# An expert stage's setup and both its ends rebuilt, and a class stage with ScalarE's order changed and four output buffers

## The chip, the cores and the metric

The kernel runs on one core of one Trainium2 chip. The time is that of one launch, in device microseconds (us), as the median of several executions. One further execution is recorded by the hardware profiler, and all rows below come from it. The engines are PE (TensorE), DVE (VectorE), ACT (ScalarE), POOL (GpSimd) and SP (SyncE, which here only issues transfers).

## The reference

The input `x` has 128 samples of 64 tokens with 256 features, in fp32. Four layers follow one another:

```python
# layer 0: sample n uses expert e = itok_B_0_7[n] (8 experts)
h = gelu(x @ Wi[e] + bi[e]); x = layernorm(x + h @ Wo[e] + bo[e]) * gamma[e] + beta[e]
# layer 1: attention block with a condition, mask and bias per sample
scale, shift = split(silu(sin_emb(timestep)) @ W_ada + b_ada)
x = layernorm(x) * (1 + scale) + shift
p = softmax(where(mask, -inf, q @ k.T / 4 + bias)); x = x + (p @ v) @ Wo + bo
x = x + gelu2((layernorm(x) * g2 + beta2) @ W1 + b1) @ W2 + b2
# layer 2: two bases from Gram-Schmidt on U and V (256 x 32), one gate per sample
x = x + strength * ((x @ basis) @ basis.T[:, :32] @ resp_w.T + resp_b + safety_bias)
# layer 3: class c = itok_B_0_2[n]; 0 and 1: two matmuls, 2: three, one of them wide
x = layernorm(x + out[c](x)) * gamma + beta
```

## The kernel before

A tile is four samples (`QS`), that is 256 tokens as two pairs of 128 rows (`PAIRS`). The first thing the kernel does is to sort the samples: once by expert for layer 0 and once by class for the last layer. `route(0)` and `route(1)` on PE and DVE work out for each tile the four samples it holds (`src_i`), and for each expert or class the first and last tile (`start_i`, `end_i`). Every tile has one expert. With these inputs there are 34 tiles in the expert stage (the eight experts have 4 or 5 each) and 34 in the class stage (two classes of short tiles with 12 and 10, one of long tiles with 11, and one with no class).

All products run as three passes over fp32 numbers that are split into a high and a low part: high by high, low by high, high by low (`passes`, L356 to L358). ACT makes the high part by a cast, DVE the low part by a subtraction (L1340, `xl`, `hid_l`, `wc_lo`). One first or second product of a tile is 16 blocks of 128x256 in three passes.

**Expert stage.** For tile `g` PE turns `xin` (L627, four transposes), ACT and DVE split it into `xh` and `xl`, PE runs FC1 and FC2 against the expert's weights `wc_hi` and `wc_lo`, and the layer norm follows on DVE, ACT and POOL into `yout`. PE turns tile `g + 1` towards the end of tile `g`. POOL's `xb` adds the bias to `xin` of the tile; only then may SP load the next `xin` into the same buffer. The weights of an expert are four pieces of 128x1024. At a change of expert ACT casts the four pieces (L1016) out of `stage`, DVE computes `wc_lo` of pieces 0 and 1 and POOL (L1785) of pieces 2 and 3. In each tile one step of Gram-Schmidt for layer 2 runs beside it, and one piece (128x192) of the attention's weights is loaded by `piece_in` and split by POOL (L1777, L1779).

SP's list in a tile is `piece_in(g + 1)`, `a_store(g)`, `a_next(g + 1)`. The last reads the four sample numbers, waits for `a_xT` and `a_xb` and issues four loads (L378). Ahead of the loops SP loads what the setup needs, then `xin` of tile 0, the constants of the layers, the whole mask in two transfers (L463), stores the embedding `emb`, and fills seven places of the class stage's input with zeros (L474).

**Attention stage.** 32 steps of one tile each, in a software pipeline. The change leaves its steps as they are, only the lead-in to step 0 (loads, `modulate` into `xm`, the turn of `xm`) is touched.

**Class stage.** `c_short` and its like hold, on each engine, the work of neighbouring tiles in a fixed order. On DVE that is, for a short tile: `xl` of the next tile, `res` of the last one, `hid_l` of this one, statistics (L1353, L1357), `neg_mean` (L1361) and `vare` (L1362), and `yout` (L1693). ACT scales `yout` by `rstd` (L1228), and POOL adds `beta` into one of two buffers of `y_ring` (L1939). `c_store` on SP issues the four stores of a tile (L442). It runs `n_c + 1` times, 35 here, of which the first writes a place that is not read.

## Time and profile before

| | us |
|---|---|
| median of 3 runs | 1697.36 (1697.08 to 1699.44) |
| the profiled execution, its own time | 1700.01 |
| its span, first to last instruction | 1698.2 |
| setup, up to the first pass of tile 0 | 0 to 31.5 |
| expert stage | 31.5 to 505.2 |
| lead-in to the attention | 505.2 to 525.5 |
| attention | 525.5 to 1486.4 |
| class stage | 1486.4 to 1677.6 |
| its last tiles and stores | 1677.6 to 1698.2 |

PE is busy for 91% of the span, DVE 73%, ACT 58%, POOL 54%, and the mean granted clock of PE is 0.965 of full speed. The stages follow one another with little overlap, so a microsecond is won or lost in one stage for whichever engine or queue ends last there. The shares of the whole span say nothing of that; the windows by stage and the waits do.

### The profile page before, as it was taken

What the parts mean: (1) busy time and instruction counts of PE and PEld (TensorE: products, weight loads), DVE (VectorE), ACT (ScalarE), POOL (GpSimd) and SP (SyncE); (2) the same over time, 40 slices, a digit from 0 to 9 for tenths busy, and PEclk for the clock granted to TensorE, in tenths of its full rate; (3) what the DMA queues carried; (4) which work ended last, traced back from release to release, by engine and by line L of the source; (5) the groups of instructions that cost most, each with busy time, mean ns of one, the idle gap of its engine ahead of it and who ended that gap; (6) DMA issues with size and microseconds to landing.
All of it is one profiled execution on the core that took longest, in us unless ns stands there. A gap on an engine that the chain in (4) does not pass through costs nothing.

```text
span 1698.2 us, 48158 instructions
## 1 busy us (share of the span) xinstructions
PE 1547.3 (91%) x15349; PEld 1476.8 (87%) x15350; DVE 1232.4 (73%) x2689; ACT 981.5 (58%) x1891; POOL 911.2 (54%) x824
## 2 busy tenths in 40 slices
PE   4899999999984899999999999999999999688996
PEld 3889989988883899999999999999999998588895
DVE  5577777777764677777777777878787876378765
ACT  3356555555552466666666666666666665355664
POOL 5455565556555465656565656565656562055433
PEclk9899999999995899999999999999999999799997
DMA  8321221222115243434343434343434340134322
GB/s 239 118 97 44 97 95 46 93 93 93 44 53 105 61 79 70 85 69 85 68 85 68 86 68 87 67 87 67 87 66 88 66 82 11 31 99 115 90 64 65
DMA packets 239607, 136.43 MB, mean 80 GB/s; under 512 B 156223, under 2 KB 228185, under 8 KB 239065
## 3 DMA queue, kind: packets, MB, share of 16 engines
q1 hardware_dynamic: 225689, 125.44, 32.1%
q10 hardware_dynamic: 13888, 10.62, 2.4%
q8 instruction: 15, 0.25, 0.1%
q14 instruction: 15, 0.12, 0.0%
HBM read 107.16 MB, written 28.84 MB: 80 GB/s over the span
## 4 chain that ended last, share of the span: by engine, by line
PE 70%; DVE 10%; issue 8%; ACT 3%; POOL 3%; ACTq 2%; SPq 2%; DMA 1%; DVEq 1%; POOLq 0%
PE ps L356 20%; PE ps L357 17%; PE ps L358 17%; PE ps L766 5%; PE ps L627 4%; DVE ht_h L1567 3%; PE ps L740 2%; PE ps L754 2%; DVE ht_l L1340 1%; DVE stats L1353 1%; ACT ps L1180 1%; PE ps L820 1%; POOL rstd L1933 1%; DVE hid_l L1340 1%; ACTq L1191 1%
## 5 line engine op out<-in xcount | busy, mean ns | idle before, releaser
L1340 DVE TENSOR_TENSOR hid_l<-hid,hid_h 128x512 fp32r<-128x512 f32 x264 | 187.2, 712 | 119.7 <-ACT hid_h L1109 80.8
L356 PE MATMUL ps<-xh,wc_hi 128*128 128x256 f32 x720 | 208.3, 289 | 26.9 <-DVE xl L1340 15.6
L356 PE MATMUL ps<-wc_hi,hid_h 128*128 128x256 f32 (+1 forms) x680 | 203.3, 299 | 18.6 <-DVE hid_l L1340 18.6
L358 PE MATMUL ps<-xh,wc_lo 128*128 128x256 f32 x720 | 204.9, 285 | 0.0
L357 PE MATMUL ps<-xl,wc_hi 128*128 128x256 f32 x720 | 204.9, 285 | 0.0
L1737 POOL TENSOR_TENSOR rstd<-vare,minus_half 128x2 f32<-128x2 f32 x99 | 77.8, 786 | 231.9 <-DVE vare L1362 231.9
L357 PE MATMUL ps<-wc_lo,hid_h 128*128 128x256 f32 (+1 forms) x680 | 195.7, 288 | 0.0
L358 PE MATMUL ps<-wc_hi,hid_l 128*128 128x256 f32 (+1 forms) x680 | 195.6, 288 | 0.0
L1021 ACT ACTIVATE hid<-ps,cols 128x256 f32<-128x256 f32 x272 | 114.1, 471 | 136.8 <-PE ps L358 136.8
L1883 POOL TENSOR_TENSOR stage<-stage,amax 128x1024 f32<-128x1024 f32 x64 | 122.1, 1908 | 115.9 <-DVE amax L1529 115.9
L356 PEld LDWEIGHTS ps<-xh,wc_hi 128*128 128x128 f32 x720 | 139.2, 193 | 34.5 <-DVE xl L1340 20.4
L1861 POOL TENSOR_TENSOR stage<-stage,maskf 128x1024 f32<-128x1024 f32 x64 | 164.4, 2589 | 0.3 <-DMA stage<-fside_Bx16xSxS 0.3
L356 PE MATMUL ps<-ht_h,wb_hi 128*128 128x256 f32 x512 | 149.5, 292 | 11.4 <-DVE ht_l L1340 11.4
L356 PEld LDWEIGHTS ps<-wc_hi,hid_h 128*128 128x128 f32 x680 | 133.5, 196 | 27.4 <-DVE hid_l L1340 21.2
L356 PE MATMUL ps<-wb_hi,hid_h 128*128 128x256 f32 x512 | 155.4, 304 | 0.0
L358 PE MATMUL ps<-wb_hi,hid_l 128*128 128x256 f32 x512 | 145.6, 284 | 0.0
L357 PE MATMUL ps<-wb_lo,hid_h 128*128 128x256 f32 x512 | 145.5, 284 | 0.0
L358 PE MATMUL ps<-ht_h,wb_lo 128*128 128x256 f32 x512 | 143.3, 280 | 0.0
L357 PE MATMUL ps<-ht_l,wb_hi 128*128 128x256 f32 x512 | 143.2, 280 | 0.0
L357 PEld LDWEIGHTS ps<-xl,wc_hi 128*128 128x128 f32 x720 | 139.4, 194 | 0.0
L358 PEld LDWEIGHTS ps<-xh,wc_lo 128*128 128x128 f32 x720 | 139.3, 193 | 0.0
L357 PEld LDWEIGHTS ps<-wc_lo,hid_h 128*128 128x128 f32 x680 | 133.8, 197 | 0.0
(276 smaller groups left out, 5119.3 us busy)
## 6 DMA issues: line engine op xcount, KB each, us to landing
stage<-fside_Bx16xSxS SPq DMA_DIRECT2D x124, 256.0 KB, 5.0
ada<-emb_dram SPq DMA_DIRECT2D x124, 128.0 KB, 2.8
xin<-x SPq DMA_DIRECT2D x144, 64.0 KB, 2.1
l_out<-yout SPq DMA_DIRECT2D x35, 256.0 KB, 2.3
out<-stage SPq DMA_DIRECT2D x140, 64.0 KB, 2.0
shared<-l_out ACTq DMA_DIRECT2D x34, 256.0 KB, 2.8
stage<-L_cond_Wi SPq DMA_DIRECT2D x8, 1024.0 KB, 5.0
stage<-L_cond_Wo SPq DMA_DIRECT2D x8, 1024.0 KB, 7.5
```

Source lines behind the costliest of these rows:

```text
L356: pe.matmul(o, lhs[0], rhs[0], start=first, stop=False)
L357: pe.matmul(o, lhs[0], rhs[1], start=False, stop=False)
L358: return pe.matmul(o, lhs[1], rhs[0], start=False, stop=last)
L627: last = pe.transpose(dst[:, c, p * P:(p + 1) * P], src[:, p, c * P:(c + 1) * P], ident)
L740: last = pe.matmul(scores[b2 * S:(b2 + 1) * S, r, n * S:(n + 2) * S] .rearrange("q (h k) -> q h k", h=2), qt[r * 32:(r + 1) * 32, c, t0:t0 ...
L766: last = pe.matmul(pv_ps[p][b2 * S:(b2 + 1) * S, c * 4 + r, :], prob_t[:, p * KC + c, r, b2 * S:(b2 + 1) * S], vblk[:, p, b2, c * 4 + r, : ...
L1021: last = act.activation(hid[:, f, :], ps[:, 1 + f // 2, (f % 2) * TQ:(f % 2 + 1) * TQ], ACT.Gelu, bias=cols[:, bass.ds(e * FC + f, 1)])
L1340: return dve.tensor_tensor(out_t, whole, high.bitcast(F32), ALU.subtract)
L1567: dve.tensor_copy(ht_h[:, :, :], ht[:, :, :]).then_inc(s["b_hth"], 1)
L1737: pool.tensor_tensor(to[:, :], of[:, :], minus_half[:, :], ALU.pow).then_inc(sem_rstd, 1)
L1861: pool.tensor_tensor(v, v, maskf[:, p:p + 1, :].to_broadcast([P, NH, S]), ALU.add)\
L1883: pool.tensor_tensor(v, v, amax[:, p, :].rearrange("q (h o) -> q h o", o=1).to_broadcast([P, NH, S]), ALU.subtract).then_inc(s["b_sub"], 1)
```

## The change

**Setup.** The constants and the weights of expert 0 are loaded from ACT's queue in place of SP's. Both orders are routed in one pass. The four sample numbers of a tile are bytes of one word, so that SP reads one value and shifts it. The whole mask is no longer loaded at once: `piece_in` loads the mask of one tile with each piece. The fills of the class stage's input stand in `fill_c`, ahead of the first piece. PE runs four matmuls on constants ahead of the turn of tile 0. The product of the embedding with `W_ada`, its sine and SiLU move from the setup to the end of the expert stage. DVE alone computes `wc_lo` of all pieces of expert 0.

**Change of expert.** ACT casts pieces 0 and 1 ahead of reading the bounds of the next expert, pieces 2 and 3 behind it. On SP the store of a tile stands ahead of the piece. DVE's `gs_select` moves from the start of a tile behind the first split of `hid`.

**Lead-in to the attention.** DVE applies gain and offset of the last tile and the first `modulate`; small preparations of biases go to POOL.

**Class stage.** ACT's `c_high` (`hid_h`) stands ahead of `c_scale`; `vare` goes to POOL and `neg_mean` is dropped. `y_ring` has four buffers. The stores go in pairs whose members count on two semaphores, and POOL waits for `c_free`, which SP raises when the store before has landed. The number of stores is rounded up to an even one, 36 here.

```diff
-        y_ring = stage[:, :, 0:PAIRS * D]
+        y_ring = stage[:, 0, :].rearrange("p (b n) -> p b n", b=4)
...
-        piece = ada[:, :, :].rearrange("p a d -> p (a d)")[:, 0:PIECE]
+        piece = wc_in[:, 0:PIECE]
...
+        def sources(eng, g):
+
+            src_word = src_bytes[:, :].bitcast(I32)
+            word = eng.value_load(src_word[0:1, bass.ds(g, 1)])
+            return [nc.s_assert_within(eng.compute_val((word >> (8 * q)) & 255), 0, B - 1,
+                                       skip_runtime_bounds_check_because="each byte is a sample's number")
+                    for q in range(QS)]
+
...
-            for b2 in range(2):
-                sp.dma_start(mask8[b2 * S:(b2 + 1) * S, :, :],
-                             inp["mask_Bx1xSxS_bk0"].rearrange("(n b) o q k -> b q (n o) k", b=2)[b2])\
-                    .then_inc(s["mask_in"], 16)
-
-            sp.wait_ge(s["emb_done"], 1)
-            sp.dma_start(emb_dram, emb).then_inc(s["emb_out"], 16)
-
-
-            sp.wait_ge(s["route_ready"], 2)
-            ends = [sp.value_load(end_i[0:1, 1, c:c + 1], min_val=1, max_val=C_TILES) for c in range(CLS)]
-            for q in [n - 1 for n in ends] + [ends[-1] + j for j in range(3)]:
-                sp.dma_start(l2_out[bass.ds(q * QS, QS)].rearrange("(a b) s d -> (b s) a d", b=2),
-                             cst[:, 0:PAIRS * D].rearrange("p (a d) -> p a d", a=PAIRS)).then_inc(s["c_filled"], 16)
+            sp.dma_start(w_ada[:, :, :], inp["L1_cond_W_ada"].rearrange("(c p) n -> p c n", p=P)).then_inc(s["ada_w_in"], 16)
+            sp.dma_start(b_ada, inp["L1_cond_b_ada"].partition_broadcast(P)).then_inc(s["ada_w_in"], 16)
+
+            def fill_c():
+                ends = [sp.value_load(end_i[0:1, 1, c:c + 1], min_val=1, max_val=C_TILES) for c in range(CLS)]
+                for q in [n - 1 for n in ends] + [ends[-1] + j for j in range(3)]:
+                    sp.dma_start(l2_out[bass.ds(q * QS, QS)].rearrange("(a b) s d -> (b s) a d", b=2),
+                                 cst[:, 0:PAIRS * D].rearrange("p (a d) -> p a d", a=PAIRS)).then_inc(s["c_filled"], 16)
+
             def piece_in(g):
                 n = sp.value_load(piece_i[0:1, 0, bass.ds(g, 1)], min_val=0, max_val=NQ - 1)
                 sp.wait_ge(s["b_w_lo"], g)
                 sp.dma_start(piece, inp["wb"][:, bass.ds(n * PIECE, PIECE)]).then_inc(s["b_w_in"], 16)
+                sp.wait_ge(s["mask_in"], g * 32)
+                for b2 in range(2):
+                    sp.dma_start(mask8[b2 * S:(b2 + 1) * S, bass.ds(n * PAIRS, PAIRS), :],
+                                 inp["mask_Bx1xSxS_bk0"][bass.ds(n * QS, QS)].rearrange("(a b) o q k -> b q (a o) k", b=2)[b2])\
+                        .then_inc(s["mask_in"], 16)
 
             def a_weights(e):
...
             def a_tiles(e):
                 g0, g1 = bounds(sp, 0, e)
                 with sp.Fori(g0, g1) as g:
+                    a_store(g)
                     piece_in(g + 1)
-                    a_store(g)
                     a_next(g + 1)
 
             sp.wait_ge(s["route_ready"], 3)
+            fill_c()
+            sp.wait_ge(s["wrap_ready"], 1)
             piece_in(0)
             a_next(0)
             with sp.Fori(0, E - 1) as e:
...
-            def c_store(j):
+            def c_store(j, sem_out):
 
                 dst_word = dst_bytes[:, :, :].rearrange("p g q -> p (g q)").bitcast(I32)
                 word = sp.value_load(dst_word[0:1, bass.ds(j, 1)])
                 dst = [nc.s_assert_within(sp.compute_val((word >> (8 * q)) & 255), 0, ROWS - 1,
                                           skip_runtime_bounds_check_because="each byte is a row of the output")
                        for q in range(QS)]
-                sp.wait_ge(s["c_out"], apart(sp, j * (16 * QS) + 3 * (16 * QS)))
                 sp.wait_ge(s["c_y"], j + 3)
                 sp.wait_ge(s["const_in"], 16)
-                store_quad(dst, ring(y_ring, (j + 1) % 2), out, s["c_out"])
+                store_quad(dst, ring(y_ring, (j + 1) % 4), out, sem_out)
...
-            with sp.Fori(0, n_c) as j:
-                c_store(j)
-            c_store(n_c)
+            n_two = sp.snap((n_c + 2) // 2)
+            with sp.Fori(0, n_two) as t:
+                t = nc.s_assert_within(t, 0, (C_TILES + 2) // 2 - 1,
+                                       skip_runtime_bounds_check_because="t is below half the number of stores")
+                c_store(t * 2, s["c_out_even"])
+                sp.wait_ge(s["c_out_odd"], apart(sp, t * (16 * QS) + 16 * QS))
+                sp.sem_inc(s["c_free"], 1)
+                c_store(t * 2 + 1, s["c_out_odd"])
+                sp.wait_ge(s["c_out_even"], apart(sp, t * (16 * QS) + 16 * QS))
+                sp.sem_inc(s["c_free"], 1)
...
-            route(1)
-            pe.wait_ge(s["route_ready"], 2)
+            pe.wait_ge(s["turned"], 4)
+            for c in range(4):
+                pe.matmul(bank(7), ident, cst[:, 0:512], start=True, stop=True)
             a_turn(0)
-
-
-            pe.wait_ge(s["setup_act"], 3)
-            for c in range(KC):
-                last = pe.matmul(bank(6), wrap[:, c, :], w_ada[:, c, :], start=(c == 0), stop=(c == KC - 1))
...
+            act.dma_start(cst[:, :], const).then_inc(s["const_in"], 16)
+            act.wait_ge(s["time_in"], 16)
+            act.dma_start(stage[:, 0, :].rearrange("p (k n) -> p k n", k=KC),
+                          inp["L0_cond_Wi"][0].rearrange("(k p) n -> p k n", p=P)).then_inc(s["a_w_in"], 16)
+            act.dma_start(stage[:, 1, :].rearrange("p (k n) -> p k n", k=FC),
+                          inp["L0_cond_Wo"][0].rearrange("(k p) n -> p k n", p=P)).then_inc(s["a_wo_in"], 16)
+
+            def cast_weight(e, n, first):
+                act.wait_ge(s["a_w_in" if n < 2 else "a_wo_in"], e * 16 + 16)
+                if n == 2 and first is not None:
+                    act.wait_ge(s["a_fc2"], first)
+                hi, _, staged = w_piece(n)
+                act.activation(hi, staged, ACT.Copy).then_inc(s["a_w_hi" if n < 2 else "a_w_mid"], 1)
+
+            cast_weight(0, 0, None)
+            cast_weight(0, 1, None)
             act.wait_ge(s["setup_ps"], 1)
...
+            with act.Fori(0, E - 1) as e:
+                a_tiles(e)
+                cast_weight(e + 1, 0, None)
+                cast_weight(e + 1, 1, None)
+                act.wait_ge(s["const_in"], 16)
+                g0, _ = bounds(act, 0, e + 1)
+                cast_weight(e + 1, 2, g0)
+                cast_weight(e + 1, 3, g0)
+            a_tiles(E - 1)
+            act.wait_ge(s["wrap_ready"], 1)
+            act.activation(wrap, wrap, ACT.Sin).then_inc(s["setup_act"], 1)
+            act.wait_ge(s["setup_act"], 2)
...
-                c_scale(g - 2)
                 act.wait_ge(s["c_gelu"], g + 2)
                 c_high(g)
...
             def a_tile(g):
-                dve.wait_ge(s["gs_step"], g + 1)
-                gs_select(g)
                 finish("a", g, xb[:, :, :], 1e-12)
...
+                        dve.wait_ge(s["gs_step"], g + 1)
+                        gs_select(g)
...
             dve.memset(bank(5), 0.0).then_inc(s["blank_ps"], 1)
+            a_weight(0, 1)
             a_xlo(0)
-            a_weight(0, 0)
-            a_weight(0, 1)
-            dve.wait_ge(s["setup_ps"], 4)
-            then(dve.tensor_tensor(emb, bank(6), b_ada, ALU.add))
-            dve.tensor_scalar(emb[:, 0:D], emb[:, 0:D], 1.0, None, ALU.add).then_inc(s["emb_done"], 1)
+            for n in (2, 3):
...
-                layer_stats(res, s["c_stat"], 2 * g + 4, s["c_var"], 1e-5)
+                for p in range(PAIRS):
+                    last = dve.bn_stats(stats[:, p, :], res[:, p, :])
+                last.then_inc(s["c_stat"], 1)
+                dve.wait_ge(s["c_stat"], apart(dve, g + 2))
+                for p in range(PAIRS):
+                    last = dve.bn_aggr(mv[:, p, :], stats[:, p, :])
+                last.then_inc(s["c_var"], 1)
                 dve.wait_ge(s["c_scaled"], g + 2)
...
+            with pool.Fori(0, E - 1) as e:
+                a_tiles(e)
+                a_weight_lo(e + 1, 2)
+                a_weight_lo(e + 1, 3)
...
+                pool.tensor_scalar(vare[:, :], mv[:, :, 1], 1e-5, None, ALU.add).then_inc(s["c_vare"], 1)
+                pool.wait_ge(s["c_vare"], apart(pool, g + 2))
...
-                pool.wait_ge(s["c_out"], apart(pool, (g + 3) * (16 * QS)))
-                pool.tensor_tensor(ring(y_ring, (g + 2) % 2), yscaled[:, :, :], row("L3_cond_beta"), ALU.add)\
+                pool.wait_ge(s["c_free"], apart(pool, g + 3))
+                pool.tensor_tensor(ring(y_ring, (g + 2) % 4), yscaled[:, :, :], row("L3_cond_beta"), ALU.add)\
...
+            pool.sem_inc(s["c_free"], 4)
+            pool.sem_inc(s["c_out_odd"], 16 * QS)
...
+            pool.wait_ge(s["c_y"], apart(pool, g1 + 3))
+            pool.sem_inc(s["c_y"], 1)
...
```

ACT at the end of an expert's last tile, before the change. The names are `wc_hi` for the high parts of the weights, `stage` for where they were loaded; ISA rows are register work and waits.

```order
L1017 COMPARE_AND_BRANCH
L1009 REGISTER_ALU
L1009 COMPARE_AND_BRANCH
```

Behind these rows the loop comes round to its head:

```order
L398 TENSOR_LOAD start_i
L398 ISA x2
L399 REGISTER_ALU
L399 TENSOR_LOAD end_i
L399 ISA x2
L1011 ISA
L1016 ACTIVATE wc_hi<-stage 128x2x512 [waits a_w_in]
L1016 ACTIVATE wc_hi<-stage 128x2x512
L1016 ACTIVATE wc_hi<-stage 128x1024 [waits a_fc2]
L1016 ACTIVATE wc_hi<-stage 128x1024
```

The same place after the change:

```order
L1039 COMPARE_AND_BRANCH
L1000 ISA
L1004 ACTIVATE wc_hi<-stage 128x2x512 [waits a_w_in] x2
L408 ISA [waits const_in]
L408 TENSOR_LOAD start_i
L408 ISA x2
L409 REGISTER_ALU
L409 TENSOR_LOAD end_i
L409 ISA x2
L1004 ACTIVATE wc_hi<-stage 128x1024 [waits a_fc2,a_wo_in]
L1004 ACTIVATE wc_hi<-stage 128x1024 [waits a_wo_in]
```

The two reads of bounds stood ahead of all four casts and stand between the second and the third now.

SP within a tile of the expert stage, before (`src_i` are the sample numbers, read four times one after the other, of which two reads are shown):

```order
L477 TENSOR_LOAD piece_i
L477 ISA x2
L479 ISA [waits b_w_lo]
L479 DMA ada<-wb 128x192
L454 ISA [waits a_y]
L454 DMA l_out<-yout 128x2x256
L373 ISA
L373 TENSOR_LOAD src_i
L373 ISA x3
...
L378 ISA [waits a_xb,a_xT]
L378 DMA xin<-x 64x256
```

And after:

```order
L457 ISA [waits a_y]
L457 DMA l_out<-yout 128x2x256
L475 ISA
L475 TENSOR_LOAD piece_i
L477 DMA wc_in<-wb 128x192
L480 ISA [waits mask_in]
L480 DMA mask<-mask_Bx1xSxS_bk 64x2x64
L381 TENSOR_LOAD src_bytes
L382 REGISTER_ALU x7
L388 ISA [waits a_xb,a_xT]
L388 DMA xin<-x 64x256
```

The store went ahead of the piece, two mask loads came in behind it (one is shown), and one read with seven shifts took the place of four reads.

ACT in a short tile of the class stage, before (`ps` with `cols` is the activation, `xh` and `hid_h` are high parts, `xm` is the scaled output):

```order
L1180 ACTIVATE ps<-ps,cols 128x256 [waits c_fc1,c_split]
L1180 ACTIVATE ps<-ps,cols 128x256
L1174 REGISTER_ALU
L1175 ACTIVATE xh<-ps 128x512 [waits c_xT]
L1228 ACTIVATE xm<-yout,rstd 128x256 [waits c_y,c_centred,c_rstd]
L1228 ACTIVATE xm<-yout,rstd 128x256
L1186 ACTIVATE hid_h<-ps 128x512 [waits c_out_ps,c_gelu]
```

And after:

```order
L1214 ACTIVATE ps<-ps,cols 128x256 [waits c_fc1,c_split]
L1214 ACTIVATE ps<-ps,cols 128x256
L1208 REGISTER_ALU
L1209 ACTIVATE xh<-ps 128x512 [waits c_xT]
L1220 ACTIVATE hid_h<-ps 128x512 [waits c_out_ps,c_gelu]
L1262 ACTIVATE xm<-yout,rstd 128x256 [waits c_y,c_centred,c_rstd]
L1262 ACTIVATE xm<-yout,rstd 128x256
```

The high part of `hid` moved ahead of the scaling.

## Rows read from the trace of the kernel before

**Rows 1.** Windows: stretch, us, busy PE, PEld, DVE, ACT, POOL; clock, DMA, GB/s
```profile
56.97:505.20 448.23, 423.59 (x3368) 408.18 (x3366) 340.20 (x772) 255.24 (x556) 254.55 (x278) 0.98 0.23 75
...
1492.80:1587.00 94.20, 79.89 (x633) 75.64 (x631) 82.23 (x232) 56.74 (x126) 54.70 (x63) 1.00 0.40 110
```

**Rows 2.** Waits of PE, 57 to 505.2 us: in total, times, longest
```profile
PE ps L356 <- DVE hid_l L1340: 13.6, 7, 2.4
PE ps L356 <- DVE wc_lo L1340: 10.7, 7, 1.7
PE ps L627 <- DMA xin<-x: 0.2, 1, 0.2
```

**Rows 3.** Timeline, setup and tile 0: start, us, engine, line, operation [idle before]
```profile
18.79 13.47 SPq L463 DMA_DIRECT2D mask<-mask_Bx1xSxS_bk  x2
...
27.31 3.78 PE L663 MATMUL ps<-ada,hid 128*128 128x512 f32 x4 [1.64 <-ACT hid L991]
31.52 0.46 PE L356 MATMUL ps<-xh,wc_hi 128*128 128x256 f32 x1 [0.42 <-DVE wc_lo L1340]
...
38.60 5.20 SPq L474 DMA_DIRECT2D l_out<-cst  x7
...
47.81 2.55 SPq L378 DMA_DIRECT2D xin<-x  x4
...
52.00 1.12 PE L627 MATMUL ps<-cst,xin 128*128 128x128 f32 x4 [6.25 <-DMA xin<-x]
...
56.97 0.28 PE L356 MATMUL ps<-xh,wc_hi 128*128 128x256 f32 x1
```

**Rows 4.** Timeline, the first change of expert
```profile
93.72 3.90 ACT L1016 ACTIVATE wc_hi<-stage 128x1024 fp32r<-128x1024 f32 x4 [1.18 <-issue]
...
96.81 5.38 POOL L1785 TENSOR_TENSOR wc_lo<-stage,wc_hi 128x1024 fp32r<-128x1024 f32 x2 [1.46 <-ACT wc_hi L1016]
...
102.16 1.26 POOL L1765 TENSOR_TENSOR xb<-xin,shared 128x512 f32<-128x512 f32 x1
...
103.65 2.48 SPq L378 DMA_DIRECT2D xin<-x  x4
...
108.03 0.60 PE L627 MATMUL ps<-cst,xin 128*128 128x128 f32 x4
...
111.34 0.28 PE L356 MATMUL ps<-xh,wc_hi 128*128 128x256 f32 x1
```

**Rows 5.** Timeline, a steady tile of the expert stage
```profile
69.48 0.28 PE L356 MATMUL ps<-xh,wc_hi 128*128 128x256 f32 x1
...
70.47 0.35 SPq L479 DMA_DIRECT2D ada<-wb  x1
...
74.60 2.48 SPq L378 DMA_DIRECT2D xin<-x  x4
...
78.69 0.66 PE L627 MATMUL ps<-cst,xin 128*128 128x128 f32 x4
...
82.06 0.28 PE L356 MATMUL ps<-xh,wc_hi 128*128 128x256 f32 x1
```

**Rows 6.** Timeline, lead-in to the attention
```profile
522.79 1.26 POOL L1867 TENSOR_TENSOR xm<-xm,ada 128x512 f32<-128x512 f32 x1 [0.67 <-DVE xm L1486]
...
525.54 1.09 PE L627 MATMUL ps<-cst,xm 128*128 128x128 f32 x4 [6.52 <-POOL xm L1869]
```

**Rows 7.** Timeline of DVE, one short tile of the class stage
```profile
1536.04 0.68 DVE L1340 TENSOR_TENSOR xl<-ps,xh 128x512 fp32r<-128x512 f32 x1
...
1537.74 0.69 DVE L1340 TENSOR_TENSOR hid_l<-ps,hid_h 128x512 fp32r<-128x512 f32 x1 [0.42 <-ACT hid_h L1186]
...
1539.48 0.17 DVE L1361 TENSOR_SCALAR neg_mean<-mv 128x2 f32<-128x2 f32 x1
...
1540.41 0.68 DVE L1340 TENSOR_TENSOR xl<-ps,xh 128x512 fp32r<-128x512 f32 x1
```

**Rows 8.** Timeline of SP's queue, two stores in the class stage
```profile
1533.41 2.63 SPq L442 DMA_DIRECT2D out<-stage  x4
...
1537.99 2.63 SPq L442 DMA_DIRECT2D out<-stage  x4
```

315 lines of the change are left out of this document (166 added, 149 removed).

## The prediction

> **What bounds the kernel now.** I read the windows first [rows 1]. In the expert stage behind its first tile (56.97 to 505.20 us) PE is busy 423.59 of 448.23 us: the stage goes at PE's pace. In the stretch of short class tiles (1492.80 to 1587.00) DVE is the fullest, 82.23 of 94.20 us, ahead of PE's 79.89, and the clock shows 1.00. PE does 633 matmuls there and a short tile has 30 (24 of the three passes, 4 turns and 2 with the rows of the output), so the stretch holds 21 tiles of 4.48 us.
>
> Then I read what PE waits for between 57 and 505 us [rows 2]: 13.6 us on `hid_l` and 10.7 us on `wc_lo`, seven times each, 24.3 us together. Seven is the number of changes of expert. A steady tile takes 82.06 - 69.48 = 12.58 us [rows 5]; 33 tiles of that are 415.1 us, so 33.1 of the 448.23 us are more than the pace, 4.7 us for each change of expert. The rest beyond the 24.3 us is time at less than full clock (0.98 in the window [rows 1]) and small change.
>
> Third, the timeline of the setup [rows 3]. PE's first pass of tile 0 starts at 31.52, its first pass of tile 1 only at 56.97, 25.45 us later where a tile takes 12.58. Between them PE waited 6.25 us for `xin` of tile 1, at 52.00. That load was issued from 47.81 to 50.36, behind two mask loads whose issue alone held SP from 18.79 for 13.47 us and seven fills from 38.60 for 5.20 us. So the start of the stage is bound by SP's list of issues, and not by anything PE or the weights do.
>
> **The start of the expert stage.** In the changed kernel SP has, where the masks' issue began at 18.79, the loads of `W_ada` and `b_ada`, some 1 us; it waits for the routing of both orders, which is now one pass; then four loads of values and the seven fills (5.20 us), then one piece of weights with two small mask loads, one word, and `xin` of tile 1 (2.55 us). I let the routing be ready at 21, the values be read at 22.5, the fills end at 28, the piece and masks at 30.5 (an estimate, below), the word at 32, and the issue end at about 34.5. At a change of expert the turn starts 1.9 us after the issue's end (106.13 to 108.03), and the first pass 3.31 us after the turn [rows 4]. That gives a turn at 36.5 and the first pass of tile 1 at 39.8 instead of 56.97: **17.2 us less**. Tile 0 must have started by 39.8 - 12.6 = 27.2. At present it starts at 31.52 behind matmuls on `ada` that hold PE for 3.78 us [rows 3] and have left this place; with them alone gone it would be 27.7, and the second routing is gone from its path too. The four warming matmuls that are new cost at most twice 3.78 us (four of the same width beside two, since those 3.78 us are four records of two), and they stand ahead of the turn of tile 0, which waits for its own load anyway. The ends: 19 us, if SP's list is 2 us quicker, and 10 us, if `xin` of tile 1 lands 7 us later than I say (the fills, 1.8 MB, and the weights are under way at the same time, or `xb` of tile 0, for which that load waits, is held up by the rows of constants).
>
> **The changes of expert.** The change fills both waits of [rows 2] on paper: ScalarE's casts of pieces 0 and 1 now stand ahead of the reading of bounds, before which it idled 1.18 us at 93.72 [rows 4], and the selection of DVE no longer stands ahead of the expert's splits. So I expect the waits on `wc_lo` and `hid_l` to shrink. But what is late next? The turn of the tile after starts at 108.03 [rows 4], and it needs `xin`, issued from 103.65 to 106.13. The issue waits for POOL's `xb` (102.16, 1.26 us), which stands behind POOL's `wc_lo` of pieces 2 and 3 (96.81, 5.38 us), which wait for ScalarE's third cast. Since the bounds are now read between the second and the third cast, the third one does not start earlier than before. So the chain third cast, `wc_lo`, `xb`, `xin`, turn, first pass at 111.34 keeps its time, and what PE gains ahead of it becomes a wait for `xin`. One change of expert waits 0.2 us for it already. I take 0.4 us a time, **3 us** for seven. The ends are -2 (the bounds now delay the third cast by their 1.18 us, less what its predecessors gain) and +10 (PE's later work of the tile, which it can take ahead of the turn, uses the time).
>
> The Trainium skill, "SBUF — State Buffer", section "Who interferes with whom", says that a DVE instruction with two inputs in SBUF and a GpSimd instruction that reads SBUF block each other; DVE's `wc_lo` has two such inputs. By that rule POOL's pair of 5.38 us [rows 4] would shed some of its time once DVE's pieces come earlier, and with a tenth off, the seven changes give 3.5 us in place of 3.
>
> Each tile now also issues two mask loads ahead of `xin`. In a steady tile SP issues the piece at 70.47 and `xin` at 74.60, and the turn at 78.69 follows the landing closely [rows 5]. But the 3.8 us between the end of the one (70.82) and the other are the store's issue and, for the most part, four reads of a sample's number, of which one word with shifts is left, and the store now stands ahead of the piece, in a time in which SP idles. That frees about 3 us for the masks. The old two, 4,096 rows of 64 bytes each, took 6.7 us apiece [rows 3]; a new one has 128 such rows, so I price it as an ordinary issue: four of `xin` take 2.48 us, that is 0.6 us each, and some 1.1 to 1.2 us the pair. The cost is nothing, with some 2 us of cover left.
>
> **From the expert stage to the attention.** The first turn of the attention waited 6.52 us until 525.54 [rows 6] and starts right behind two additions of POOL, 1.26 us each. DVE now does them, in about 0.69 us each by its own operation of that size [rows 7], and `m_lo` of 0.69 comes behind them instead of ahead: 1.1 + 0.7 = 1.8 us. The matmuls on `ada`, their activations and the table changes now stand in this stretch and could take it back. I take **1.5 us**, between 0 and 3. The attention stage itself is not touched.
>
> **The short class tiles.** DVE is the bound. In its row it waits 0.42 us for `hid_h` once in a tile and computes `neg_mean` (0.17) and `vare` [rows 7], about 0.15 us for both as I estimate, since such small ones start before the one ahead has ended. The change puts ScalarE's `hid_h` ahead of the scaling, takes `neg_mean` out and gives `vare` to POOL. From 4.48 us that leaves 3.91; the tile shown here takes 1540.41 - 1536.04 = 4.37 us, which leaves 3.80. PE's busy time is 79.89/21 = 3.80 a tile, so it goes no lower. I take 3.85: 0.63 us less, for some 21 tiles 13.2 us. The stores: SP now takes 1537.99 - 1533.41 = 4.58 us for one, 2.63 of it issue [rows 8]. With one semaphore it waits for the landing of the store just issued; with two that alternate, for the one before. I estimate 4.25 us (bounds 2.63 and 4.58). That is 0.4 us more than a tile, 8.8 us over 22 tiles, and the two more buffers of `yout` take up two stores, 8.5 us. I take 1.7 us off for the rest and for the ends of the stretch: **11.5 us**, between 3 (store-paced: 4.58 down to 4.35 only) and 13.
>
> **The end.** The loop of stores now runs in pairs, 36 instead of 35, all at the end of which SP is the last to work. One more is 4.25 us; the last real one comes 0.6 us earlier by the shorter chain of DVE. **3.6 us more**, between 2.6 (issue alone) and 4.6.
>
> Sum: 17.2 + 3 + 1.5 + 11.5 - 3.6 = 29.6 us. The profiled execution took 1700.0 us (span 1698.2), so 1670.4; the median of the runs is 1697.4, 2.6 lower, which gives **1668 us**.
>
> **Rivals.** (1) The start gains less: `xin` of tile 1 lands late in the crowd of transfers, 10 instead of 17 us: 1675. (2) The stores still pace the short tiles: SP stays near 4.4 us, the gain there is 3 to 6: 1675. For it speaks that SP has 4.58 already; against it the buffers. (3) The changes of expert lose their waits wholly, because PE has enough work of its own ahead of that turn: 24.3 us of [rows 2] in place of 3, so 21 more: 1647. Against it speaks the chain of [rows 4]. (4) Slower: the small mask loads. If a pair costs SP more than the 3 us, every tile waits for the rest. To eat 29.6 us over 33 tiles it takes 0.9 us each, so a pair of 4 us, 2 us a load: for it speaks that the old ones cost 6.7 us each, against it their 32 times more rows. At 5 us a pair it would be 1668 + 33 x 2 = 1734. The Trainium skill, "DMA: Bandwidth & Descriptors", section "Specifications", says that transfers under 512 bytes stay below line rate; rows of 64 bytes are such, and with that the landing, but not the issue, would grow. (5) No change: the start's time is not bound by SP but by the weights of expert 0, and the rest cancels: 1697.
>
> **How the numbers follow.** The forecast has 0.50, rival 1 0.17, rival 2 0.15, rival 3 0.11, rival 4 0.04, rival 5 0.03. The range is 1650 to 1684: below, part of rival 3; above, rivals 1 and 2 together (7 + 7 us) and a little. It leaves out most of rival 3, and rivals 4 and 5. A difference of 0.2% (3.4 us) is about what a measurement of this kernel can tell from none. Faster by more than that: 0.93; within it: 0.03; slower: 0.04.
>
> **What the profile after would show.** Right: the first pass of tile 1 near 40 us; waits of PE in the expert stage that name `xin` at the seven changes of expert in place of `wc_lo` and `hid_l`; about 445 us from there to the stage's end; short class tiles at 3.85 us with DVE without a gap before `hid_l`; stores that run behind by two at the end of the short tiles; a longer row of stores at the end. Wrong: a turn of tile 1 beyond 40 us, a wait for `xin` in steady tiles, POOL's last addition waiting for a free buffer throughout the short tiles.

## The result, and the profile after

The changed kernel takes **1683.27 us** (median of 4 runs, 1681.8 to 1684.9) against 1698.4 us of the kernel before in the same comparison (4 runs, 1697.08 to 1703.08). The ratio is 0.9911, with a 95% interval of 0.9895 to 0.9927: 15 us less. The forecast was 1668 us, 30 us less, with a range of 1650 to 1684. The median lies at the very end of the range, with two of its four runs beyond it, and half of the forecast gain is missing. The profiled execution took 1681.8 us (span 1679.9), 18.2 us less than the profiled one of before; the stages below are from these two and sum to their spans. A stage of one execution has a scatter of its own: five of the traces below run the same instructions in the 32 tiles (the four in which only the class stage or the end is changed, and the one with the fills in the attention stage) and give 432.0 to 435.8 us there. In the four, which share the setup too, the first pass of tile 1 comes at 45.2 to 46.7 us, so the 45.03 of the table is at the early end.

| stage, bounded by PE's passes | before | after | forecast | measured |
|---|---|---|---|---|
| start, to the first pass of tile 1 | 56.97 | 45.03 | -17.2 | -11.9 |
| 32 tiles, to the first pass of tile 33 | 435.2 | 434.5 | -3 | -0.8 |
| to the first turn of the attention | 33.4 | 31.6 | -1.5 | -1.7 |
| attention, and on to the class stage | 960.8 | 962.7 | 0 | +1.8 |
| 22 short class tiles | 100.6 | 92.2 | -11.5 | -8.4 |
| long class tiles | 82.4 | 82.1 | 0 | -0.3 |
| the end | 28.8 | 31.8 | +3.6 | +3.0 |

The windows of the changed kernel, the expert stage from tile 1 to 33 and a stretch of short class tiles (columns as in [rows 1]):

```profile
45.03:479.50 434.47, 412.50 (x3266) 397.82 (x3265) 317.63 (x750) 248.30 (x540) 255.14 (x269) 0.98 0.25 77
...
1480.00:1560.00 80.00, 73.40 (x583) 69.54 (x582) 73.35 (x175) 52.54 (x118) 56.80 (x77) 1.00 0.43 119
```

PE and DVE are now equally full in the short tiles (73.4 of 80 us), where DVE led before. What PE waits for in the expert stage:

```profile
PE ps L358 <- DVE hid_l L1296: 16.7, 7, 2.4
PE ps L358 <- DVE wc_lo L1296: 5.2, 7, 0.7
```

Against [rows 2] the wait for `wc_lo` has halved (10.7 to 5.2 us) and the one for `hid_l` has grown (13.6 to 16.7). No wait names `xin`, which the prediction expected at each change of expert. Nor have the changes become shorter: the 14 tiles on both sides of the seven changes take 208.8 us before and 209.5 after, while the 18 steady ones went from 226.4 to 225.0 (12.50 each). The 0.8 us of the table are in the steady tiles.

The setup, in the timeline:

```profile
32.89 1.69 POOL L1818 TENSOR_TENSOR xb<-xin,shared 128x512 f32<-128x512 f32 x1 [5.86 <-issue]
...
36.12 2.48 SPq L388 DMA_DIRECT2D xin<-x  x4
...
40.32 1.12 PE L638 MATMUL ps<-cst,xin 128*128 128x128 f32 x4 [1.70 <-DMA xin<-x]
```

And the fills, in SP's own timeline:

```profile
22.61 8.69 SPq L471 DMA_DIRECT2D l_out<-cst  x7
```

The same seven fills had taken 5.20 us [rows 3]. POOL's `xb` of tile 0, for which `xin` of tile 1 waits, came at 32.89, after 5.86 us in which POOL was idle; the last constants it waits for (`rows`) landed at 30.15. It ended at 34.58, while SP was busy with the issue of the two mask loads until 35.04.

A change of expert, DVE and then POOL:

```profile
153.90 2.62 DVE L1381 CAST hid_h<-hid 128x512 fp32r<-128x512 f32 x1
156.56 1.64 DVE L1296 TENSOR_TENSOR hid_l<-hid,hid_h 128x512 fp32r<-128x512 f32 x1
158.11 0.41 DVE L1381 CAST hid_h<-hid 128x512 fp32r<-128x512 f32 x1
158.56 0.69 DVE L1296 TENSOR_TENSOR hid_l<-hid,hid_h 128x512 fp32r<-128x512 f32 x1
```

```profile
148.64 1.35 POOL L1830 CAST wb_hi<-wc_in 128x192 f32 x1
150.21 1.31 POOL L1832 TENSOR_TENSOR wb_lo<-wc_in,wb_hi 128x192 f32 x1 [0.23 <-POOL wb_hi L1830]
151.49 4.75 POOL L1838 TENSOR_TENSOR wc_lo<-stage,wc_hi 128x1024 fp32r<-128x1024 f32 x2
156.20 1.44 POOL L1818 TENSOR_TENSOR xb<-xin,shared 128x512 f32<-128x512 f32 x1
```

Read the durations, not the waits: the same cast takes 2.62 us beside POOL's `wc_lo` and 0.41 us two rows on; the same subtraction takes 1.64 us beside `xb` and 0.69 us later. DVE is never idle here and yet stands. It works the other way too: DVE's two `wc_lo` run from 147.84 to 151.06, and beside them POOL's split of the attention's piece takes 1.35 and 1.31 us, against 0.34 and 0.59 at the first change before (at three of the seven the second took 1.64 even then). The Trainium skill, "SBUF — State Buffer", section "Who interferes with whom", says that between GpSimd and a DVE instruction in a two-port mode, or one with two inputs in SBUF beside a GpSimd read, whoever starts first keeps the shared ports for the whole instruction and the other fully blocks. The subtractions here agree; of the cast the rows show the block, and not the mode it runs in.

Before the change DVE reached the same cast only when POOL's `wc_lo` had ended (102.19 in [rows 4]), and stood beside `xb`:

```profile
102.21 1.50 DVE L1345 CAST hid_h<-hid 128x512 fp32r<-128x512 f32 x1
```

PE's first passes of three neighbouring short class tiles, in separate windows of PE's timeline:

```profile
1541.47 0.38 PE L358 MATMUL ps<-xh,wc_hi 128*128 128x256 f32 x1
...
1545.74 0.39 PE L358 MATMUL ps<-xh,wc_hi 128*128 128x256 f32 x1 [0.48 <-DVE xl L1296]
...
1549.64 0.39 PE L358 MATMUL ps<-xh,wc_hi 128*128 128x256 f32 x1
```

The tiles alternate: 4.27 us with a wait for `xl`, and 3.90 us without any.

### The profile page after: what moved, and what is told of

The parts are those of the page before. It is cut to its first block, busy times and chain, and to the rows that moved or that the text cites. A ratio compares the mean times of both kernels' runs of the same rounds, so it can differ in the third digit from the quotient of the medians.

```text
span 1679.9 us, 48104 instructions
## 1 busy us (share of the span) xinstructions
PE 1548.1 (92%) x15353; PEld 1477.7 (88%) x15354; DVE 1213.2 (72%) x2614; ACT 981.4 (58%) x1891; POOL 928.2 (55%) x853
## 4 chain that ended last, share of the span: by engine, by line
PE 74%; DVE 10%; issue 6%; ACT 3%; SPq 1%; POOL 1%; DMA 1%; ACTq 1%; DVEq 1%; POOLq 0%
PE ps L358 21%; PE ps L360 18%; PE ps L359 18%; PE ps L773 5%; PE ps L638 5%; DVE ht_h L1616 3%; PE ps L747 3%; PE ps L761 2%; DVE hid_l L1296 1%; DVE ht_l L1296 1%; ACT ps L1214 1%; PE ps L827 1%; DVE hid_h L1381 1%; PE ps L820 1%; PE ps L693 1%
## 5 line engine op out<-in xcount | busy, mean ns | idle before, releaser
L1296 DVE TENSOR_TENSOR hid_l<-hid,hid_h 128x512 fp32r<-128x512 f32 x264 | 193.0, 734 | 118.4 <-ACT hid_h L1143 82.1
```

Source lines behind the costliest of these rows:

```text
L1296: return dve.tensor_tensor(out_t, whole, high.bitcast(F32), ALU.subtract)
```

## The experiments

Each is the changed kernel with the edit shown. "Expert" is the time of its 32 tiles (434.5 us in the changed kernel). The kernel before ran beside each and had medians of 1697.5 to 1699.0 us. Differences of about 2 us between medians, and an "expert" between 432.0 and 435.8, are no more than scatter.

### What holds a change of expert

**POOL's `wc_lo` in halves.**

```diff
-                pool.tensor_tensor(lo, staged, hi.bitcast(F32), ALU.subtract).then_inc(s["a_w_last"], 1)
+                for h in range(2):
+                    v = slice(h * FC // 4, (h + 1) * FC // 4)
+                    last = pool.tensor_tensor(lo[:, v, :], staged[:, v, :], hi[:, v, :].bitcast(F32), ALU.subtract)
+                last.then_inc(s["a_w_last"], 1)
```

> The changed kernel, with POOL's wc_lo of pieces 2 and 3 in two instructions of 512 columns each in place of one of 1024. Theory P (DVE's cast of hid at a change of expert cannot run while one of POOL's instructions on wc_lo runs, and so waits for the end of a whole one, 2.4 us): the cast waits at most 1.2 us, PE's second wait at a change falls from 2.55 to about 1.4 us, with less time at half clock behind it, 1.2 to 2.5 us for each of seven, 8 to 17 us less than the changed kernel. Theory X (the prediction's: xin, behind POOL's xb, bounds the change of expert): xb comes no earlier, POOL has two more instructions, 0 to 1 us more.

Measured: 1681.9 us, ratio 0.9903 (0.9888 to 0.9918); expert 433.1. DVE:

```profile
156.38 1.53 DVE L1381 CAST hid_h<-hid 128x512 fp32r<-128x512 f32 x1
157.94 1.64 DVE L1296 TENSOR_TENSOR hid_l<-hid,hid_h 128x512 fp32r<-128x512 f32 x1
159.51 1.51 DVE L1381 CAST hid_h<-hid 128x512 fp32r<-128x512 f32 x1
```

The cast takes 1.53 us in place of 2.62, for it waits for a half instruction, as theory P says. But now the ones behind it are held as well, and new waits come up (PE's waits, in all, times, longest):

```profile
PE ps L358 <- DVE hid_l L1296: 10.1, 7, 1.5
PE ps L693 <- DVE uvt_l L1296: 6.9, 7, 1.0
PE ps L638 <- DMA xin<-x: 5.5, 7, 0.9
```

The gain of 6.6 us on `hid_l` is turned into waits for `uvt_l` and for `xin`, and the 8 to 17 us that theory P forecast do not come: 433.1 is inside the scatter. `xin` is the bound behind the first one, and the halves push it back themselves: the four take 5.22 us together where two whole ones took 4.75, and `xb` behind them 1.74 in place of 1.44.

**`xb` of the first tile ahead of `wc_lo`.** In outline, since the loop over an expert's tiles is peeled for it:

```diff
             with pool.Fori(0, E - 1) as e:
                 a_tiles(e)
+                a_xb(g1, e + 1)
                 a_weight_lo(e + 1, 2)
                 a_weight_lo(e + 1, 3)
```

> The changed kernel, with POOL's xb of an expert's first tile ahead of wc_lo of pieces 2 and 3 in place of behind them, so that xin of the next tile can be loaded 4.7 us earlier. Theory X: xin was the bound, each change of expert gets up to 2 us shorter, 5 to 14 us less. Theory P: the turn never waited for xin; POOL's wc_lo comes 1.3 us later and with it DVE's cast, so each change of expert gets 0.5 to 1.3 us longer, 3 to 9 us more.

Measured: 1683.0 us, ratio 0.9914 (0.9901 to 0.9928); expert 435.3. `xin` is issued 5.9 us after the old expert's last pass in place of 8.8, and the tiles are no shorter. No wait names `xin`, and `hid_l` costs 20.3 us in place of 16.7. As theory P says, `xin` was not the first bound; the 3 to 9 us more that it forecast do not show beyond the scatter.

**ACT casts the first half of `hid`.**

```diff
-                        if f >= 5 and f % 2 == 1:
+                        if f <= 3 and f % 2 == 1:
...
-                    if j < 2:
+                    if j >= 2:
```

> The changed kernel, with ACT casting the first half of hid (blocks 0 to 3) and DVE the second half, in place of the reverse, in every tile of the expert stage. Theory P: ACT's cast is not held by POOL, DVE has only the subtraction left to be held, so PE's second wait falls from 2.55 to 1.0 to 1.8 us, 5 to 14 us less. Theory X: no change within 2 us. A rival for both: ACT's cast comes behind its GELUs and is late in all tiles, then every steady tile is longer than 12.50 us.

Measured: 1680.2 us, ratio 0.9892 (0.9876 to 0.9907); expert 430.2, steady tiles still 12.50. The expert stage is 4.3 us shorter, just below the scatter and below the 5 us that theory P gave at the least. The waits for `hid_l` fall to 6.9 us and those for `xin` come to 9.0. ACT's casts of `hid` take 0.63 us each beside POOL as elsewhere. DVE is still held, now in its two subtractions (2.89 and 1.77 us):

```profile
155.29 4.59 DVE L1296 TENSOR_TENSOR hid_l<-hid,hid_h 128x512 fp32r<-128x512 f32 x2
```

**Both bounds at once.** ACT's cast as before, the bound from a register, and POOL's piece of weights where POOL idles:

```diff
-                a_tiles(e)
+                g0 = a_tiles(e)
...
-                act.wait_ge(s["const_in"], 16)
-                g0, _ = bounds(act, 0, e + 1)
...
-                    a_finish(g, gs_norm)
...
+                    def between():
+                        pool.wait_ge(s["b_w_in"], apart(pool, g * 16 + 16))
+                        pool.tensor_copy(wb_hi[:, v], piece).then_inc(s["b_w_hi"], 1)
...
+                        pool.wait_ge(s["gs_norm2"], g + 1)
...
+                    a_finish(g, between)
...
-                    piece_in(g + 1)
                     a_next(g + 1)
+                    piece_in(g + 1)
```

> The changed kernel with four edits in the expert stage: ACT casts the first half of hid and DVE the second; ACT takes the next expert's first tile from the register that holds the end of this one, with no read between casts 2 and 3; POOL splits the piece of the attention's weights between shift and the norm, where it idles, in place of ahead of wc_lo; SP issues xin ahead of piece and masks. Theory P+X (DVE held by POOL's wc_lo, then xin behind POOL's xb): POOL's wc_lo and xb come 1.2 to 2.7 us earlier, PE's waits at a change of expert fall from 3.5 us (and 4.2 in all with the slow clock above a steady pair of tiles) to 1 to 2 us: 14 to 25 us less than the changed kernel. If POOL's earlier wc_lo instead stops DVE's wc_lo of pieces 0 and 1, the first wait grows by as much and 0 to 8 us are left.

Measured: 1697.6 us, ratio 1.0002 (0.9991 to 1.0013); expert 448.6, 14 us more. POOL shows why:

```profile
167.47 0.35 POOL L1826 CAST wb_hi<-wc_in 128x192 f32 x1 [3.71 <-DMA wc_in<-wb]
168.05 0.60 POOL L1828 TENSOR_TENSOR wb_lo<-wc_in,wb_hi 128x192 f32 x1 [0.23 <-POOL wb_hi L1826]
```

The piece, issued behind `xin` at 165.27, is waited for in front of the norm, and DVE's chain with the next `xl` behind it: PE waits 12.6 us for `xl`, which it did not before. My own edit of SP's order had put a load on the path. Without it (the edit is against the kernel just measured):

```diff
-                    a_next(g + 1)
                     piece_in(g + 1)
+                    a_next(g + 1)
```

> The kernel of the four boundary edits without the fourth: SP issues piece and masks ahead of xin again, as in the changed kernel. In the run before, POOL stood 4.2 us in each change of expert for a piece that SP had issued behind xin, and the norm and xl behind it came late. Theory P+X: with the piece there in time, POOL's wc_lo starts right behind cast 2, at about 1.3 us after the last FC2 pass, DVE's hid_l and xin come in time, and a change of expert costs 0.5 to 2 us of waits: 17 to 28 us less than the changed kernel in the expert stage. If DVE is still held by the two instructions of wc_lo wherever they stand, 3 to 6 us less, as with ACT's cast alone.

Measured: **1674.1 us**, ratio 0.9852 (0.9834 to 0.9871); expert 424.7, 9.8 us less than the changed kernel:

```profile
PE ps L638 <- DMA xin<-x: 8.7, 7, 1.4
PE ps L358 <- DVE wc_lo L1295: 4.7, 7, 0.7
PE ps L693 <- DVE uvt_l L1295: 3.7, 7, 0.5
PE ps L358 <- DVE hid_l L1295: 2.2, 7, 0.3
```

The wait for `hid_l` is down from 16.7 to 2.2 us. Of the four that are left `xin` is the largest, behind POOL's `wc_lo` (5.09 us) and `xb` (1.73). The 9.8 us are less than the 17 forecast at the least: `xin` is still issued 8.32 us after the old expert's last pass, against 8.77. POOL's `wc_lo` begins 1.30 us after that pass in place of 2.39, with the piece's split out of its way. ACT's cast alone brought 4.3 us; how the rest divides between the split and the dropped read, no run separates.

### What holds the start

**The fills behind `xin` of tile 1.**

```diff
-            fill_c()
             sp.wait_ge(s["wrap_ready"], 1)
             piece_in(0)
             a_next(0)
+            fill_c()
```

> The changed kernel, with the seven fills of zeros issued behind the first piece, masks and xin of tile 1 in place of ahead of them. Theory S (SP's list of issues bounds the start, and the fills took 8.69 us of it because the queues were full of the loads before): xin of tile 1 is issued by 30 in place of 36.1, the first pass of tile 1 starts at 38 to 40 in place of 45.0, 5 to 7 us less. Theory R (the rows of constants, which POOL's xb of tile 0 waits for, land late whatever SP issues next): xb stays near 32.9 and xin of tile 1 near 34.5, 1 to 2 us less.

Measured: 1686.9 us, ratio 0.9933 (0.9919 to 0.9946). POOL's `xb` ends at 33.31 and `xin` of tile 1 is issued at 33.53 in place of 36.12, which is near what theory R gave (34.5). Tile 1 starts at 41.17, 3.9 us earlier: 2.5 of them by the turn (37.80 in place of 40.32), 1.3 by PE's clock behind it (below). But the tile then takes 20.58 us: its next `xin` is issued at 51.75 behind the fills and the store, and PE waits 5.7 us for it.

**The later constants behind `xin`, the fills ahead of the last expert.**

```diff
-            sp.dma_start(rows[:, :, :], inp["rows_packed"].partition_broadcast(P)).then_inc(s["rows_in"], 16)
...
-            fill_c()
...
             piece_in(0)
             a_next(0)
+            sp.dma_start(rows[:, :, :], inp["rows_packed"].partition_broadcast(P)).then_inc(s["ada_w_in"], 16)
...
+            fill_c()
             a_tiles(E - 1)
```

> The changed kernel, with the loads of the rows of constants of the later layers, W_ada and b_ada (2.2 MB) behind xin of tile 1, and the seven fills ahead of the last expert's tiles. Only the experts' own constants (3 MB) are left ahead. Theory S+R (the start is bound by the bytes and issues ahead of xin of tile 1, 12.4 MB in the first 45 us): POOL's xb of tile 0 comes at 30 in place of 32.9, xin of tile 1 is issued by 32 in place of 36.1, the first pass of tile 1 starts near 40 in place of 45.0, and tile 1 has no wait of 5.8 us for its next xin as in the kernel with the fills right behind: 4 to 6 us less than the changed kernel. If the start is bound by the weights of expert 0, it stays near 45. Rival: the fills cost again ahead of the last expert, 1 to 3 us there.

(`W_ada` and `b_ada` move with the rows.) Measured: 1686.0 us, ratio 0.9931 (0.9917 to 0.9946). Tile 1 starts at 39.60, and two later tiles give the gain back, 4.5 us in tile 1 and 4.8 in tile 31. SP's queue:

```profile
31.78 2.52 SPq L388 DMA_DIRECT2D xin<-x  x4
...
39.82 3.32 SPq L457 DMA_DIRECT2D l_out<-yout  x1
...
47.71 2.49 SPq L388 DMA_DIRECT2D xin<-x  x4
```

The issue of one store takes 3.32 us (0.4 in a steady tile) with 4.2 MB issued just ahead of it, and the next `xin` stands behind that store.

**The fills in the attention stage, constants as they were.**

```diff
-            fill_c()
             sp.wait_ge(s["wrap_ready"], 1)
...
             b_step(0)
+            fill_c()
             sp.wait_ge(s["c_filled"], 16 * (CLS + 3))
```

> The changed kernel, with the seven fills in the attention stage's second step in place of the setup; all else as in the changed kernel. Theory S+R: xb of tile 0 near 32, xin of tile 1 issued near 33.5 in place of 36.1, the first pass of tile 1 near 41 in place of 45.0, and no later wait for xin, since nothing stands ahead of tile 0's store: 3.5 to 4.5 us less, the attention unchanged within 1 us. If the fills hold SP's loads of the attention's second step, that step is 2 to 5 us longer and nothing is gained.

Measured: 1681.1 us, ratio 0.9893 (0.9875 to 0.9911). Tile 1 starts at 45.02, as in the changed kernel: no gain at the start. SP waits until 35.09 for `xb` with nothing to issue, and `xb` itself takes 2.61 us here (32.25 to 34.86) against 1.30 in the run with the fills behind `xin`. The turn comes 1.0 us earlier than in the changed kernel (39.29), and PE's clock takes that back. From the turn to the first pass of tile 1, in the changed kernel, with the fills behind `xin`, and here (windows as in [rows 1]):

```profile
40.32:45.03 4.71, 4.71 (x28) 4.71 (x29) 0.69 (x1) 0.60 (x1) 2.04 (x3) 0.68 0.91 330
...
37.80:41.17 3.37, 3.37 (x28) 3.37 (x29) 0.94 (x2) 0.60 (x1) 2.61 (x4) 1.00 0.37 121
...
39.29:45.02 5.73, 5.73 (x28) 5.73 (x29) 0.69 (x1) 0.60 (x1) 1.86 (x3) 0.54 0.91 301
```

The same 28 matmuls take 3.37 us at a granted clock of 1.00 (2.4 GHz) and 5.73 at 0.54, most of the time at the lower level of 1.2 GHz. In the changed kernel the clock reads 0.50 from 33.12 to 43.36, after PE had waited 2.99 us for `hid_l`; here it fell at 37.79, while PE stood 4.54 us ahead of the turn. With the fills behind `xin` PE had waited 2.43 us for `hid_l` too, and the clock did not fall. So with the fills gone the issue of `xin` moves 1.0 to 2.6 us and `xb` becomes the bound; what tile 1 gains by it depends on the clock.

### The class stage and the end

**POOL's root ahead of its addition.**

```diff
-                c_offset(g - 2)
                 c_root(g - 1)
+                c_offset(g - 2)
```

> The changed kernel, with POOL's vare and rstd ahead of its addition of beta in the short class tiles in place of behind it. In the changed kernel the tiles alternate between 3.90 and 4.28 us. Theory V (vare stands behind POOL's addition of 1.28 us, so rstd, ACT's scaling and yout come late every second tile): all short tiles take 3.90 us, PE's own pace, 22 x 0.19 = 4 us less. Theory W (the stores of 4.26 us on average pace the tiles): no change, 4.09 us on average. Rival: the addition now comes behind the wait for mv, the buffers of the output come free later, and tiles get longer.

Measured: 1691.3 us, ratio 0.996 (0.9946 to 0.9974); short tiles 96.0 us in place of 92.2, and the end 3.1 us longer. The rival holds: POOL waits 22.1 us for `mv` (1480 to 1560 us) with the addition behind it.

**The order of ACT undone.**

```diff
-                c_high(g)
                 c_scale(g - 2)
+                c_high(g)
```

> The changed kernel, with ACT's scaling ahead of the high cast again in the short class tiles. The prediction has the wait of 0.42 us for hid_h in each tile from this order: short tiles of 4.09 us on average become 4.2 to 4.4, 3 to 8 us more over 22 tiles. If instead the gain of the class stage came from vare, neg_mean and the stores alone, no change within 1 us.

Measured: 1698.0 us, ratio 1.0 (0.9989 to 1.0011); short tiles 106.1 us, 4.77 a tile, 13.9 us more than the changed kernel and 5.6 more than before:

```profile
1548.58 0.69 DVE L1296 TENSOR_TENSOR hid_l<-ps,hid_h 128x512 fp32r<-128x512 f32 x1 [0.89 <-ACT hid_h L1220]
```

The 0.42 us of [rows 7] have become 0.89: ACT waits 19.4 us for `rstd` between 1480 and 1560, and its high cast stands behind that. `rstd` now comes behind `vare` on POOL; that this is what made it late is argued, as no run has the old order with `vare` on DVE. The order is worth far more than its wait in the old row; the other edits of the stage lose time without it.

**`vare` on DVE.**

```diff
-                pool.tensor_scalar(vare[:, :], mv[:, :, 1], 1e-5, None, ALU.add).then_inc(s["c_vare"], 1)
+                dve.tensor_scalar(vare[:, :], mv[:, :, 1], 1e-5, None, ALU.add).then_inc(s["c_vare"], 1)
```

> The changed kernel, with vare on DVE again (neg_mean stays out) in the class stage, the high cast still ahead. POOL's addition then no longer stands between mv and vare, and rstd comes about 0.5 us earlier, DVE does 0.08 us more a tile. If POOL's turn sets the tiles of 4.28 us, the average falls from 4.19 over the 22 tiles to 3.95 to 4.0, 3 to 5 us less. If DVE bounds them, 0.1 us a tile more, 2 us more.

Measured: 1682.9 us, ratio 0.9903 (0.9882 to 0.9924); short tiles 93.3 us, alternating 3.90 and 4.41. The slow one of the two is 0.13 longer, the fast one the same. So POOL's turn does not set the slow one; that DVE does fits the 0.13 and PE's wait for `xl`, though no run takes work off DVE there.

**35 stores.**

```diff
-            n_two = sp.snap((n_c + 2) // 2)
+            n_two = sp.snap((n_c + 1) // 2)
+            n_odd = sp.snap(n_c + 1 - n_two * 2)
...
+            with sp.Fori(0, n_odd) as t:
...
+                c_store(last, s["c_out_even"])
+                sp.wait_ge(s["c_out_even"], apart(sp, last * (8 * QS) + 16 * QS))
```

> The changed kernel, with 35 stores in place of 36: 17 pairs and one more. The prediction has one store as 4.25 us at the end: 4.1 us less, and nothing else changes. If the last store is hidden behind other work of the end, no change.

Measured: 1679.6 us, ratio 0.9892 (0.9874 to 0.9911). The end takes 28.5 us in place of 31.8, 3.3 of the 4.1 us expected.

### Together

**A first sum, with the flawed order.** All edits, among them `xin` ahead of the piece everywhere, and at the start ahead of the wait for `wrap_ready` too.

> The kernel with the four edits of the expert stage, with xin of tile 1 ahead of piece and masks at the start, the 2.2 MB of later constants ahead of the last expert, the fills in the attention stage's second step, and 35 stores. From the stages of the runs so far: 14 to 25 us less in the expert stage, 5 to 6 at its start without the later wait, 4 at the end. 1655 to 1662 us if the stages add up; 1665 to 1672 if the boundary edits bring only what ACT's cast brought (4 us), 1670 or more if the fills or constants hold SP where they stand now.

Measured: 1688.0 us, ratio 0.9932 (0.9913 to 0.995); expert 445.7 with the wait for `xl` as above, the start 41.35.

**The best version.** The edits of the boundary run at 1674.1 us, with the later constants ahead of the last expert, the fills in the attention stage, and 35 stores:

```diff
-            sp.dma_start(rows[:, :, :], inp["rows_packed"].partition_broadcast(P)).then_inc(s["rows_in"], 16)
...
-            fill_c()
             sp.wait_ge(s["wrap_ready"], 1)
             piece_in(0)
             a_next(0)
...
+            sp.dma_start(rows[:, :, :], inp["rows_packed"].partition_broadcast(P)).then_inc(s["ada_w_in"], 16)
...
             a_tiles(E - 1)
```

> The three boundary edits of the run before (ACT's cast of the first half of hid, no read between casts 2 and 3, POOL's piece between shift and norm), the 2.2 MB of later constants ahead of the last expert, the fills in the attention stage, and 35 stores. The stages so far: expert stage 424.7 us from tile 1 on, 5 to 6 us less at the start if the constants' bytes bound POOL's xb of tile 0 and nothing now holds the store of tile 0, 3.4 us less at the end. 1664 to 1668 us if these add up; if the 2.2 MB cost again where they stand, 1668 to 1673.

Measured: **1663.1 us**, ratio 0.9788 (0.977 to 0.9806), 20 us less than the changed kernel. Tile 1 starts at 39.79, the expert stage takes 424.2, the end 28.5. POOL and SP at the start:

```profile
29.50 1.26 POOL L1824 TENSOR_TENSOR xb<-xin,shared 128x512 f32<-128x512 f32 x1 [3.10 <-DVE res L1419]
```

```profile
30.99 2.60 SPq L388 DMA_DIRECT2D xin<-x  x4
...
39.36 0.40 SPq L457 DMA_DIRECT2D l_out<-yout  x1
```

`xb` no longer waits for constants but for DVE, as in a steady tile, and the store is issued in 0.40 us. The constants were not moved alone, with the fills left in the setup: which of the two the 5 us belong to, no run separates.

## Why the prediction was wrong

**The start (17.2 forecast, 11.9 measured).** The mechanism holds: with the masks' issue gone, `xin` of tile 1 is issued at 36.12 in place of 47.81 and tile 1 starts 12 us earlier. Two sizes in the sum were off, 5.2 us together. First, `xin` was to be issued at 32 and came 4.1 us later. The term that failed is the fills: I gave them the 5.20 us of [rows 3], and they took 8.69, until 31.30 in place of 28, which is 3.3 of the 4.1 us. Behind them stood a second bound that I had only as a possible disturbance (rival 1, at 0.17): POOL's `xb`, late with the constants, ended at 34.58. That is why the fills moved away bring only 1.0 to 2.6 us of the issue, and fills and 2.2 MB of constants moved together bring `xb` to 29.50 in place of 32.89 and `xin` to 30.99. Second, I took 3.31 us from turn to first pass out of [rows 4]; at the start it is 4.71 us (40.32 to 45.03), as it had been 4.97 in [rows 3], at a granted clock of 0.68. The row that fitted the place was in my own group. One reading was off as well without weight in the sum: the old mask loads did not take 6.7 us apiece. The first was issued in 0.70 us and the second in 12.73, so the pair gives no price for a load.

**The changes of expert (3 forecast, 0.8 measured).** The 0.8 us are in the steady tiles; the changes gained nothing that shows beyond the scatter (208.8 us before, 209.5 after, 207.0 to 210.8 in the five further traces). Two steps failed. The later one is "what PE gains ahead of it becomes a wait for `xin`": the gain became a longer wait for `hid_l`. The earlier one is "the third one does not start earlier than before". Counted from the end of the old expert's last pass, and alike at all seven changes within 0.1 us unless a range is given:

| | before | after |
|---|---|---|
| first pass of the new expert | 1.28 to 1.74 | 0.74 |
| third cast | 0.8 | 0.1 |
| POOL's `wc_lo`, first of two | 2.0 | 2.4 |
| DVE's cast of `hid`, start | 7.4 | 4.8 |
| DVE's cast of `hid`, duration | 1.50 | 2.62 |
| issue of `xin` | 8.85 | 8.77 |

The third cast did start earlier, and POOL's `wc_lo` still began later, because DVE's own `wc_lo`, now early, held POOL's split of the attention's piece (1.35 and 1.31 us). DVE in turn, rid of the selection that had stood in its way (1.55 us at the first change; it now comes behind the second split), reached its cast as POOL's second `wc_lo` began (153.90 in 153.87 to 156.24), where it used to come just behind its end and stood beside `xb` alone. I had cited the very rule of the Trainium skill ("SBUF — State Buffer", "Who interferes with whom") and applied it to POOL's time alone, in POOL's favour, and POOL's pair did shorten (5.38 to 4.75 us); the larger effect is on DVE's short instructions behind POOL's long ones. The chain through `xb` and `xin` exists, as three runs show, but only as the next bound once DVE is free.

**The lead-in (1.5, 1.7)** came as forecast: the first turn of the attention waits 4.6 us for `xm` in place of 6.52. **The attention** (0 forecast, 2.1 more from its first turn to its last) has the same instructions. In its second step, from one turn to the next, the same waits stand, the mean granted clock is 0.74 in place of 0.77, and the step takes 31.8 us in place of 29.9. Two of the experiments (ACT's cast of the first half, and the later constants behind `xin`) have 29.9 to 30.0 us there at 0.77, the others 31.4 to 32.0 at 0.74 to 0.75. So the length goes with the clock; why the clock is lower in most, no run here shows.

**The short class tiles (11.5, 8.4).** The stated floor, "it goes no lower" than 3.80, was too low: PE's own pace is 3.90, the tile without a wait. And the stage keeps it only in every second tile; with 4.28 in the others the mean is 4.09 in place of 3.85. The stores did not pace the tiles: they take 4.1 and 4.4 in turn, 4.26 on average (forecast 4.25), and the buffers took it up as forecast. The size of the order's part was wrong in its kind: 0.42 us a tile was read from a row in which other parts were still in their old places; undone alone, it costs 13.9/22 = 0.63.

**The end (3.6, 3.0)** holds: 3.3 us less with one store fewer, where one had been put at 4.25.

**The base.** In medians the gain is 15.1, between the profiled executions 18.2. The kernel before was profiled 1.6 us above its median and the changed one 1.5 us below. Of the 14.5 us between the forecast gain (29.6) and the medians' (15.1), 11.4 are in the terms above and 3.1 are this spread. That the median still falls inside the range, by 0.7 us, says nothing for the working.

Of the rivals, the first (constants late) was part of what happened: the start lost 5.2 us against the forecast where it said 7, the issue of the fills and the clock included. The second did not, as the stores do not pace the tiles, nor did the third. The small mask loads (the fourth) cost nothing in steady tiles (12.50 us each), though a pair takes 1.55 us and not 1.1.

## What to carry to other kernels

When an engine is the bound of a stage and seems busy, look at the durations of its instructions beside those of the same form elsewhere: a cast of 0.41 us that takes 2.6 is a wait that no list of waits shows. Before a gain is credited to an earlier start, ask what long instruction of the neighbour will now be met from its beginning, and keep long ones short, or put the short ones on an engine whose instructions did not lengthen (here ACT). At a start, count the megabytes ahead of the first load that matters and put what is needed late at a quiet place, not merely behind it.
